# A compact table for the first MAX8 of a two-stage top-16 selection

## The chip, the cores and the metric

The kernel runs on one core of one Trainium2 chip. The metric is the device time of one execution in microseconds (us), here the median of several runs. A core has five engines that run their own instruction streams and wait for one another through semaphores: TensorE (PE in the profile), VectorE (DVE), ScalarE (ACT), GpSimd (POOL) and SyncE (SP), which issues the transfers here.

## The reference

Only the second half matters for the change. For each of 3327 rows and each of 8 heads, two lists of 128 similarities are ranked, and the 16 largest of each are kept (`sx`, `sy`). All 256 sums of one of the first and one of the second are formed, and the 16 largest sums select experts.

```
sx, ix = jax.lax.top_k(sim[0], TOPK)           # TOPK = 16, of 128 keys
sy, iy = jax.lax.top_k(sim[1], TOPK)
all_scores = (sx[..., :, None] + sy[..., None, :]).reshape(b, n, HEADS, TOPK * TOPK)
scores, pk_idx = jax.lax.top_k(all_scores, TOPK)
w_down = down_embed[pk_idx]; w_up = up_embed[pk_idx]
h = gelu(einsum('bnd,bnhkd->bnhk', x, w_down))
h = softmax(scores, axis=-1) * h
return einsum('bnhk,bnhkd->bnd', h, w_up)
```

Ahead of it a graph layer averages each row's neighbours through a 3327 x 3327 adjacency matrix, combines them with the row itself and adds the result to `x`.

## The kernel before, in words

The rows are cut into 26 tiles of 128 (T = 26; the last is shorter). The program is a hand-written software pipeline: each engine has a function `step(i, b, live)` that is called for i = 0 to T + 1 after a start-up part, and the order of the calls in it is the order of that engine's instructions. In step i, VectorE ranks tile i+1 and selects for tile i, TensorE aggregates neighbours for tile i+3 and computes similarities for tile i+1, and GpSimd works on tiles i-2 to i+4.

Both lists are sorted in descending order, so the sum of entry i of the first and entry j of the second can be among the 16 largest only if (i+1)(j+1) <= 16. These are S = 50 sums, called slots. GpSimd's `pairs` writes them for the 8 heads into `cand`, in seven additions, one for each rectangle of `RECTS`; the last of them raises the semaphore `cand_ready`. The experts' rows are gathered by slot too, so every later step works on 50 slots a head.

The ranking on VectorE is `rank(t, b, sb_, g)`, called with g = 0 to 3 for each tile, four lists of 128 at a time: four MAX8 (line 835) take the eight largest of each, four MATCH_REPLACE8 (line 840, each recorded with a MATCH_VALUE_LOAD) strike them out, and four MAX8 (line 845) take the next eight. The selection is `take(t, b, sb_, h0)`, called for the heads 0 to 3 and again for 4 to 7: four MAX8 over the first `TOP8` = 41 slots of `cand` (line 857; the slots that can be among the eight largest all lie there), four MATCH_REPLACE8 over 50 slots into `rem1` (line 862), four MAX8 over `rem1` (line 867), and four MATCH_REPLACE8 into `rem2` (line 872). The first `take` of a tile waits for `cand_ready`, the last instruction of the second raises `top_ready`.

In a middle step VectorE's order is rank 0, rank 1 (with the sum and reciprocal of the softmax of tile i-1 between), take heads 0 to 3, rank 2, take heads 4 to 7, rank 3. Between the parts of rank 3 it writes the neighbours' count and its reciprocal (lines 813 and 817) for tile i+3. ScalarE scales the aggregate by this reciprocal (line 590), and TensorE then turns it (line 1107).

GpSimd's order in a middle step is `fall_top(i-1)` (line 404, waits for `top_ready`), `mask_part(i+4)` (478), `pairs(i)` (388, waits for rank 3 of tile i, semaphore `ranked`), `residual(i+2)` (441, waits for ScalarE's `r`, line 600), `mean_of(i+2)`, `weigh(i-1)` (411), `rstd_of(i+2)`, `normalise_weights`, `sum_heads` and `scale_by_gelu` for i-1, `low_of_x2t(i+2)`, `fall(i)` (397, reads `cand`) and `finish(i-2)` (471).

After the last ranking, in step 25, the order on VectorE has nothing between rank 3 of tile 25 and the selection of tile 25 but the softmax sum of tile 24. Then come `fall_top(25)` on GpSimd, two exponentials and `taken` on ScalarE, `weigh_last` on VectorE (lines 904 to 912), two products on TensorE, and the last store.

Of the kernel before, what the change touches and what calls it, by code (L numbers as in the profile page):

```python
# [38 lines left out]
P = 128  # L39
D = 256  # L40
KD = D // P
HEADS, KEYS, TOPK = 8, 128, 16
# [6 lines left out]
RECTS = [(0, 1, 16), (1, 1, 8), (2, 1, 5), (3, 1, 4), (4, 1, 3), (5, 3, 2), (8, 8, 1)]  # L49
SLOTS = [(i0 + a) * TOPK + b for i0, ni, nj in RECTS for a in range(ni) for b in range(nj)]  # L50
S = len(SLOTS)
assert SLOTS == [i * TOPK + j for i in range(TOPK) for j in range(TOPK) if (i + 1) * (j + 1) <= TOPK]
TOP8 = 1 + max(n for n, s in enumerate(SLOTS) if (s // TOPK + 1) * (s % TOPK + 1) <= 8)


def graph_and_experts(nc, x, adj_t, wself_t, wnb_t, wcomb, bcols, bcomb, wq_t, keys_t, down_t, up, out):
# [13 lines left out]
    with ExitStack() as ctx:  # L70
        def sb(name, shape, dt=F32):
            return ctx.enter_context(nc.sbuf_tensor(name, shape, dt))
# [65 lines left out]
        rest = sb("rest", [P, 4, KEYS])  # L138
        s16 = sb("s16", [P, 2, 2, HEADS, TOPK])
        cand = sb("cand", [P, 2, HEADS, S])  # L140

        cvec = cand[0:1].rearrange("p b h s -> p (b h s)")[:, 0:3 * D].rearrange("p (n d) -> p n d", n=3)
        top = sb("top", [P, HEADS, TOPK])
# [83 lines left out]
        def at_least(eng, s, value):  # L227

            if value > 0:
                eng.wait_ge(s, value)  # L230
# [101 lines left out]
        def _(pool):  # L332
# [47 lines left out]
            def pairs(t, b):  # L380

                pool.wait_ge(ranked, 4 * t + 4)
                slot = 0
                for i0, ni, nj in RECTS:
                    o = cand[:, b, :, slot:slot + ni * nj].rearrange("p h (i j) -> p h i j", j=nj)
                    sx = s16[:, b, 0, :, i0:i0 + ni].rearrange("p h (i o) -> p h i o", o=1)
                    sy = s16[:, b, 1, :, 0:nj].rearrange("p h (o j) -> p h o j", o=1)
                    last = pool.tensor_tensor(o, sx.to_broadcast([P, HEADS, ni, nj]),  # L388
                                              sy.to_broadcast([P, HEADS, ni, nj]), ALU.add)
                    slot += ni * nj  # L390
                last.then_inc(cand_ready, 1)

            def fall(t, b):
# [87 lines left out]
            def step(i, b, live):  # L481
                if live(-1):
                    fall_top(i - 1)
                if live(4):
                    mask_part(i + 4, b)
                if live(0):
                    pairs(i, b)
                if live(2):
                    residual(i + 2, b)
                    mean_of(i + 2)  # L490
                if live(-1) and live(0):
                    weigh(i - 1)
                if live(2):
                    rstd_of(i + 2)
                if live(-1) and live(0):
                    normalise_weights(i - 1)
                    sum_heads(i - 1)
                    scale_by_gelu(i - 1, 1 - b)
                if live(2):
                    low_of_x2t(i + 2)  # L500
                if live(0):
                    fall(i, b)
                if i == T:
                    finish(i - 3, 1 - b)
                if live(-2) and not (i == T - 1):
                    finish(i - 2, b)
# [240 lines left out]
        def _(dve):  # L747
# [73 lines left out]
            def signal(ins, b):  # L821
                count[b] += 1
                ins.then_inc(steps[b], 1)
                return count[b]
# [27 lines left out]
            def take(t, b, sb_, h0, *others):  # L852

                hs = range(h0, h0 + 4)
                if h0 == 0:
                    dve.wait_ge(cand_ready, t + 1)
                n = {h: signal(dve.max(top[:, h, 0:8], cand[:, b, h, 0:TOP8]), sb_) for h in hs}  # L857
                if others:
                    others[0]()
                for h in hs:  # L860
                    dve.wait_ge(steps[sb_], n[h])
                    n[h] = signal(dve.match_replace(rem1[:, h], top[:, h, 0:8], cand[:, b, h], TAKEN), sb_)  # L862
                if others:
                    others[1]()
                for h in hs:
                    dve.wait_ge(steps[sb_], n[h])
                    n[h] = signal(dve.max(top[:, h, 8:16], rem1[:, h]), sb_)  # L867
                for h in hs:
                    if h == 0:
                        at_least(dve, taken_ready, t)  # L870
                    dve.wait_ge(steps[sb_], n[h])
                    last = dve.match_replace(rem2[:, h], top[:, h, 8:16], rem1[:, h], TAKEN)  # L872
                    if h < HEADS - 1:
                        signal(last, sb_)
                if h0 + 4 == HEADS:
                    last.then_inc(top_ready, 1)
# [37 lines left out]
            def step(i, b, live):  # L914
# [22 lines left out]
                if live(0):  # L937
                    take(i, b, b, 0)
                if live(1):
                    rank(i + 1, 1 - b, b, 2)  # L940
                if live(0):
                    take(i, b, b, 4)
# [336 lines left out]
```

## Time and profile before

| | us |
|---|---|
| median of 3 runs | 467.29 (466.82 to 467.65) |
| the profiled execution's own time | 466.25 |
| its span, from the first to the last instruction | 464.5 |
| busy, of the span: VectorE | 438.2 (94%) |
| TensorE products | 416.1 (90%) |
| ScalarE | 356.1 (77%) |
| GpSimd | 293.6 (63%) |
| granted TensorE clock, mean | 0.969 |

1.75 us of the profiled execution lie outside the span. Busy time says how much of the span an engine had an instruction in flight; an engine's instructions can overlap at their ends, so durations in a row do not add up to the time that the row takes. What an instruction costs its engine is read from one start to the next.

### The profile page before, as it was taken

Reading aid. Unit: us, or ns where it says so; the run is one execution under the profiler, and the core shown is the slowest. Engines: PE = TensorE matmul, PEld = TensorE weight load, DVE = VectorE, ACT = ScalarE, POOL = GpSimd, SP = SyncE. Lnnn points to the kernel's source line nnn. Section 1 sums busy time; section 2 is a strip of 40 time slices with the busy share of each in tenths; the row PEclk is TensorE's granted clock in tenths of the full one; section 3 lists DMA queues with packets and bytes.
Section 4 is the critical chain, followed back from the end, with each engine's and each line's share of the span. In section 5 each row is a group of like instructions: output and inputs, shape, how many; then the busy total and the mean of one; then the engine's idle time right before and its main releaser. Section 6 shows DMA issues by size and latency. Waiting matters only on the chain.

```text
span 464.5 us, 10812 instructions
## 1 busy us (share of the span) xinstructions
PE 416.1 (90%) x2659; PEld 285.1 (61%) x2659; DVE 438.2 (94%) x3113; ACT 356.1 (77%) x637; POOL 293.6 (63%) x625
## 2 busy tenths in 40 slices
PE   2799899999999999999999999999999999997412
PEld 2588556766676567666776667667766776673101
DVE  5876979999999999999999999999999999999983
ACT  3856548888888888898889888988898889846432
POOL 4656335657765776567756776677666866677552
PEclk9999999999999999999999999999999999998955
DMA  8996702245225532553245324542454241000001
GB/s 285 392 422 227 289 4 72 99 171 181 95 89 183 182 106 78 183 182 114 85 168 181 132 72 163 183 147 67 152 183 159 73 157 36 12 13 0 13 13 34
DMA packets 21069, 62.67 MB, mean 135 GB/s; under 512 B 2395, under 2 KB 16526, under 8 KB 17806
## 3 DMA queue, kind: packets, MB, share of 16 engines
q1 hardware_dynamic: 21006, 61.98, 38.4%
q8 instruction: 21, 0.34, 0.3%
q14 instruction: 42, 0.34, 0.2%
HBM read 55.42 MB, written 3.41 MB: 127 GB/s over the span
## 4 chain that ended last, share of the span: by engine, by line
DVE 38%; PE 22%; POOL 20%; issue 9%; ACT 7%; SPq 2%; DMA 2%; POOLq 0%; ACTq 0%; DVEq 0%
DVE rest L840 9%; DVE s L835 6%; DVE s L845 6%; POOL cand L388 5%; PE ob_bank L1117 5%; PE sim_ps L1142 5%; DVE rem L862 4%; DVE rem L872 4%; DVE top L867 3%; DVE top L857 2%; PE agg_ps L1091 2%; POOL mask L478 2%; PE agg_ps L1090 2%; POOL prob L416 2%; ACT inv L580 2%
## 5 line engine op out<-in xcount | busy, mean ns | idle before, releaser
L1091 PE MATMUL agg_ps<-hi,mask 128*128 128x257 f16 x650 | 146.7, 273 | 0.0
L1090 PE MATMUL agg_ps<-lo,mask 128*128 128x256 f16 x625 | 139.8, 273 | 0.0
L840 DVE MATCH_REPLACE8 rest<-s,sim_sb 128x128 f32<-128x128 f32 x416 | 110.0, 275 | 0.0
L835 DVE MAX8 s<-sim_sb 128x8 f32<-128x128 f32 x416 | 89.3, 276 | 1.0 <-ACT sim_sb L624 1.0
L845 DVE MAX8 s<-rest 128x8 f32<-128x128 f32 x416 | 89.6, 277 | 0.0
L624 ACT ACTIVATE sim_sb<-sim_ps,wsim_scale 128x512 f32<-128x512 f32 x104 | 70.8, 681 | 18.7 <-PE sim_ps L1142 18.6
L1142 PE MATMUL sim_ps<-wsim_hi,x2t_hi 128*128 128x512 f16 x208 | 79.8, 384 | 2.4 <-DVE wsim_lo L806 1.9
L1142 PE MATMUL sim_ps<-wsim_lo,x2t_hi 128*128 128x512 f16 x208 | 79.4, 382 | 0.0
L1091 PEld LDWEIGHTS agg_ps<-hi,mask 128*128 128x128 f16 x650 | 65.1, 100 | 7.7
L1090 PEld LDWEIGHTS agg_ps<-lo,mask 128*128 128x128 f16 x625 | 61.2, 98 | 7.1 <-issue 0.2
L1142 PE MATMUL sim_ps<-wsim_hi,x2t_lo 128*128 128x512 f16 x208 | 62.3, 381 | 0.0
L441 POOL TENSOR_TENSOR x<-r,x_cur 128x256 f32<-128x256 f32 x25 | 19.2, 767 | 67.5 <-ACT r L600 67.5
L388 POOL TENSOR_TENSOR cand<-s 128x64 f32<-128x64 f32 (+5 forms) x182 | 47.0, 295 | 19.4 <-DVE s L845 19.3
L580 ACT ACTIVATE inv<-raw 128x1280 bf16<-128x1280 int32 x44 | 53.2, 1257 | 0.0
L586 ACT ACTIVATE mask<-inv 128x2560 f16<-128x2560 bf16 x22 | 51.7, 2350 | 0.0
L1117 PE MATMUL ob_bank<-wab,lhs 128*128 128x256 f32 x200 | 49.9, 392 | 0.0
L1117 PEld LDWEIGHTS ob_bank<-wab,lhs 128*128 128x128 f32 x200 | 35.9, 189 | 6.9
L872 DVE MATCH_REPLACE8 rem<-top,rem 128x50 f32<-128x50 f32 x208 | 38.1, 195 | 0.2 <-issue 0.2
L862 DVE MATCH_REPLACE8 rem<-top,cand 128x50 f32<-128x50 f32 x208 | 38.1, 195 | 0.0
L1142 PEld LDWEIGHTS sim_ps<-wsim_hi,x2t_hi 128*128 128x128 f16 x208 | 20.4, 98 | 26.6 <-issue 8.9
L1142 PEld LDWEIGHTS sim_ps<-wsim_hi,x2t_lo 128*128 128x128 f16 x208 | 20.3, 98 | 25.0 <-POOL x2t_lo L465 0.7
L840 DVE MATCH_VALUE_LOAD rest<-s,sim_sb 128x8 f32 x416 | 32.8, 79 | 0.0
(144 smaller groups left out, 806.2 us busy)
## 6 DMA issues: line engine op xcount, KB each, us to landing
raw<-in_adj_t SPq DMA_DIRECT2D x25, 1664.0 KB, 7.4
x_cur<-in_x SPq DMA_DIRECT2D x25, 128.0 KB, 7.0
out_x<-out_sb SPq DMA_DIRECT2D x25, 128.0 KB, 6.3
xs_cur<-xs SPq DMA_DIRECT2D x24, 128.0 KB, 7.3
xs<-in_x SPq DMA_DIRECT2D x3, 768.0 KB, 7.2
x<-in_wq_t SPq DMA_DIRECT2D x4, 512.0 KB, 10.9
raw<-in_adj_t SPq DMA_DIRECT2D x2, 832.0 KB, 8.3
x<-in_keys_t SPq DMA_DIRECT2D x4, 256.0 KB, 11.6
```

What stands on the lines that cost most here:

```text
L388: last = pool.tensor_tensor(o, sx.to_broadcast([P, HEADS, ni, nj]), sy.to_broadcast([P, HEADS, ni, nj]), ALU.add)
L580: act.activation(inv[:, r], raw[:, b, r], ACT.Relu, bias=1.0, scale=-1.0).then_inc(inv_ready, 1)
L624: act.activation(sim_sb[:, b, 4 * g:4 * g + 4], sim_ps[g % 2][:], ACT.Copy, scale=wsim_scale[:, 2:3]).then_inc(sim_ready, 1)
L835: done = [signal(dve.max(best[k][:, 0:8], sim_sb[:, b, q]), sb_) for k, q in enumerate(rows)]
L840: done[k] = signal(dve.match_replace(rest[:, k], best[k][:, 0:8], sim_sb[:, b, q], TAKEN), sb_)
L845: last = dve.max(best[k][:, 8:16], rest[:, k])
L862: n[h] = signal(dve.match_replace(rem1[:, h], top[:, h, 0:8], cand[:, b, h], TAKEN), sb_)
L872: last = dve.match_replace(rem2[:, h], top[:, h, 8:16], rem1[:, h], TAKEN)
L1090: pe.matmul(agg_ps[b][:, 0:D], mask[:, b, c], lo[:, c], start=False, stop=False)
L1091: mm = pe.matmul(agg_ps[b][:, 0:D + 1], mask[:, b, c], hi[:, c, 0:D + 1], start=(c == 0), stop=(c == T - 1))
L1117: mm = pe.matmul(ob_ps, lhs4[:, q], wab[:, q], start=False, stop=(q == 3))
L1142: mm = pe.matmul(sim_ps[g % 2][:].rearrange("p a k -> p (a k)"), lhs[:, k], rhs[:, k, g * 512:(g + 1) * 512], start=(n == 0), stop=(n == l ...
```

## The change

`pairs` now writes, after its seven additions into `cand`, four more into a new table `first`, which holds for each head only the 20 sums with (i+1)(j+1) <= 8: rectangles of 1x8, 1x4, 2x2 and 4x1. `cand_ready` is raised by the last of the eleven. The first MAX8 of the selection reads the 20 columns of `first` instead of the first 41 of `cand`. Everything else still reads `cand`.

```diff
-TOP8 = 1 + max(n for n, s in enumerate(SLOTS) if (s // TOPK + 1) * (s % TOPK + 1) <= 8)
+FIRST_RECTS = [(0, 1, 8), (1, 1, 4), (2, 2, 2), (4, 4, 1)]
+FIRST = sum(ni * nj for _, ni, nj in FIRST_RECTS)
...
+        first = sb("first", [P, 2, HEADS, FIRST])
...
             def pairs(t, b):
 
                 pool.wait_ge(ranked, 4 * t + 4)
-                slot = 0
-                for i0, ni, nj in RECTS:
-                    o = cand[:, b, :, slot:slot + ni * nj].rearrange("p h (i j) -> p h i j", j=nj)
...
+                for table, rects in ((cand, RECTS), (first, FIRST_RECTS)):
+                    slot = 0
+                    for i0, ni, nj in rects:
+                        o = table[:, b, :, slot:slot + ni * nj].rearrange("p h (i j) -> p h i j", j=nj)
+                        sx = s16[:, b, 0, :, i0:i0 + ni].rearrange("p h (i o) -> p h i o", o=1)
+                        sy = s16[:, b, 1, :, 0:nj].rearrange("p h (o j) -> p h o j", o=1)
+                        last = pool.tensor_tensor(o, sx.to_broadcast([P, HEADS, ni, nj]),
+                                                  sy.to_broadcast([P, HEADS, ni, nj]), ALU.add)
+                        slot += ni * nj
                 last.then_inc(cand_ready, 1)
...
-                n = {h: signal(dve.max(top[:, h, 0:8], cand[:, b, h, 0:TOP8]), sb_) for h in hs}
+                n = {h: signal(dve.max(top[:, h, 0:8], first[:, b, h]), sb_) for h in hs}
```

On GpSimd, in a middle step, this stood from the last part of the mask to the residual (`s` are the ranked lists, `x` the table of residual rows; the shape is that of what is written):

```order
L478 TENSOR_SCALAR mask<-raw 128x768 [waits agg_done,raw_loaded_odd]
L388 TENSOR_TENSOR cand<-s 128x8x16 [waits ranked]
L388 TENSOR_TENSOR cand<-s 128x8x8
L388 TENSOR_TENSOR cand<-s 128x8x5
L388 TENSOR_TENSOR cand<-s 128x8x4
L388 TENSOR_TENSOR cand<-s 128x8x3
L388 TENSOR_TENSOR cand<-s 128x8x6
L388 TENSOR_TENSOR cand<-s 128x8x8
L441 TENSOR_TENSOR x<-r,x_cur 128x256 [waits x_loaded_odd,r1_ready]
```

and this stands there in the changed kernel, whose lines are numbered four higher from here on:

```order
L482 TENSOR_SCALAR mask<-raw 128x768 [waits agg_done,raw_loaded_odd]
L392 TENSOR_TENSOR cand<-s 128x8x16 [waits ranked]
L392 TENSOR_TENSOR cand<-s 128x8x8
L392 TENSOR_TENSOR cand<-s 128x8x5
L392 TENSOR_TENSOR cand<-s 128x8x4
L392 TENSOR_TENSOR cand<-s 128x8x3
L392 TENSOR_TENSOR cand<-s 128x8x6
L392 TENSOR_TENSOR cand<-s 128x8x8
L392 TENSOR_TENSOR first<-s 128x8x8
L392 TENSOR_TENSOR first<-s 128x8x4 x3
L445 TENSOR_TENSOR x<-r,x_cur 128x256 [waits x_loaded_odd,r1_ready]
```

Four additions over 64, 32, 32 and 32 elements a partition stand between the old seven and the residual; no order of old instructions changes.

In the last step of the pipeline GpSimd has no mask and no residual left. From the pairs of tile 25 to the end of its part for tile 24, before:

```order
L388 TENSOR_TENSOR cand<-s 128x8x8
L411 TENSOR_TENSOR sel<-e,taken 128x400 [waits taken_ready,e1_ready]
L416 TENSOR_TENSOR prob<-sel,zrec 128x400 [waits zrec_ready,pool_step]
L425 TENSOR_TENSOR sel<-prob 128x200 [waits pool_step]
L427 TENSOR_TENSOR sel<-sel 128x100 [waits pool_step]
L429 TENSOR_TENSOR coef<-sel 128x50 [waits pool_step]
L435 TENSOR_TENSOR w<-coef,gelu_all 128x50 [waits gelu_ready,wt_done,pool_step]
L397 TENSOR_TENSOR below<-cand 128x400 [waits cand_ready,e1_ready]
L404 TENSOR_TENSOR drop<-top 128x128 [waits top_ready,e16_ready]
```

and now:

```order
L392 TENSOR_TENSOR first<-s 128x8x8
L392 TENSOR_TENSOR first<-s 128x8x4 x3
L415 TENSOR_TENSOR sel<-e,taken 128x400 [waits taken_ready,e1_ready]
L420 TENSOR_TENSOR prob<-sel,zrec 128x400 [waits zrec_ready,pool_step]
L429 TENSOR_TENSOR sel<-prob 128x200 [waits pool_step]
L431 TENSOR_TENSOR sel<-sel 128x100 [waits pool_step]
L433 TENSOR_TENSOR coef<-sel 128x50 [waits pool_step]
L439 TENSOR_TENSOR w<-coef,gelu_all 128x50 [waits gelu_ready,wt_done,pool_step]
L401 TENSOR_TENSOR below<-cand 128x400 [waits cand_ready,e1_ready]
L408 TENSOR_TENSOR drop<-top 128x128 [waits top_ready,e16_ready]
```

The four additions now stand ahead of the whole series that ends in `below` and `drop` of tile 25, and ahead of the signal for VectorE's selection of tile 25.

## Rows read from the trace of the kernel before

**Rows 1.** The page's first part, busy time of each engine and instructions:
```profile
PE 416.1 (90%) x2659; PEld 285.1 (61%) x2659; DVE 438.2 (94%) x3113; ACT 356.1 (77%) x637; POOL 293.6 (63%) x625
```

**Rows 2.** Busy time by stretch: columns PE, PEld, DVE, ACT, POOL, clock, DMA:
```profile
200.00:215.30 15.30, 15.09 (x99) 10.35 (x98) 15.30 (x118) 13.39 (x25) 10.38 (x24) 1.00 0.41 139
```

**Rows 3.** Who waited for whom over the span: us in total, times, longest:
```profile
POOL x L441 <- ACT r L600: 67.5, 25, 4.2
...
PEld tp_ps L1107 <- ACT aggn L590: 17.2, 25, 1.0
...
DVE top L857 <- POOL cand L388: 1.4, 1, 1.4
```

**Rows 4.** VectorE by time in one middle step: start, us, operation, count:
```profile
202.11 0.85 DVE L835 MAX8 s<-sim_sb 128x8 f32<-128x128 f32 x4
202.88 0.07 DVE L840 MATCH_VALUE_LOAD rest<-s,sim_sb 128x8 f32 x1
...
203.91 0.86 DVE L845 MAX8 s<-rest 128x8 f32<-128x128 f32 x4
204.69 0.85 DVE L835 MAX8 s<-sim_sb 128x8 f32<-128x128 f32 x4
...
206.50 0.27 DVE L881 TENSOR_REDUCE zsum<-e 128x8 f32<-128x128 f32 x1
...
212.42 0.49 DVE L857 MAX8 top<-cand 128x8 f32<-128x41 f32 x4
212.83 0.07 DVE L862 MATCH_VALUE_LOAD rem<-top,cand 128x8 f32 x1
...
213.54 0.54 DVE L867 MAX8 top<-rem 128x8 f32<-128x50 f32 x4
213.99 0.07 DVE L872 MATCH_VALUE_LOAD rem<-top,rem 128x8 f32 x1
```

**Rows 5.** GpSimd by time in the same step:
```profile
202.27 1.81 POOL L388 TENSOR_TENSOR cand<-s 128x128 f32<-128x128 f32 x7 [0.53 <-DVE s L845]
206.69 0.73 POOL L441 TENSOR_TENSOR x<-r,x_cur 128x256 f32<-128x256 f32 x1 [2.62 <-ACT r L600]
```

**Rows 6.** GpSimd's groups, two forms of the additions (busy, mean ns):
```profile
L388 POOL TENSOR_TENSOR cand<-s 128x64 f32<-128x64 f32 x52 | 15.8, 305 | 0.0
L388 POOL TENSOR_TENSOR cand<-s 128x32 f32<-128x32 f32 x26 | 6.6, 254 | 0.0
```

**Rows 7.** The page's group of all of these additions:
```profile
L388 POOL TENSOR_TENSOR cand<-s 128x64 f32<-128x64 f32 (+5 forms) x182 | 47.0, 295 | 19.4 <-DVE s L845 19.3
```

**Rows 8.** TensorE by time in the same step, ahead of the aggregate's transpose:
```profile
200.96 0.38 PE L1142 MATMUL sim_ps<-wsim_lo,x2t_hi 128*128 128x512 f16 x1
201.18 0.59 PE L1142 MATMUL sim_ps<-wsim_hi,x2t_lo 128*128 128x512 f16 x2
201.98 0.44 PE L1107 MATMUL tp_ps<-ident,aggn 128*128 128x128 f32 x2 [0.21 <-ACT aggn L590]
```

**Rows 9.** VectorE by time after the last ranking:
```profile
455.81 0.58 DVE L904 TENSOR_TENSOR sel<-e,taken 128x400 f32<-128x400 f32 x1 [0.71 <-ACT taken L652]
...
457.03 0.79 DVE L908 TENSOR_TENSOR sel<-prob 128x200 f32<-128x200 f32 x1
457.85 0.26 DVE L909 TENSOR_TENSOR sel<-sel 128x100 f32<-128x100 f32 x1
```

**Rows 10.** GpSimd by time in that stretch:
```profile
447.08 1.80 POOL L388 TENSOR_TENSOR cand<-s 128x128 f32<-128x128 f32 x7 [2.13 <-DVE s L845]
...
452.64 0.85 POOL L397 TENSOR_TENSOR below<-cand 128x400 f32<-128x400 f32 x1
453.73 0.40 POOL L404 TENSOR_TENSOR drop<-top 128x128 f32<-128x128 f32 x1 [0.24 <-DVE rem L872]
...
456.87 0.72 POOL L471 TENSOR_TENSOR out_sb<-up_keep,x 128x256 f32<-128x256 f32 x1 [2.06 <-ACT up_keep L657]
```

More of the change, by code:

```diff
@@ L52 @@
 assert SLOTS == [i * TOPK + j for i in range(TOPK) for j in range(TOPK) if (i + 1) * (j + 1) <= TOPK]
-TOP8 = 1 + max(n for n, s in enumerate(SLOTS) if (s // TOPK + 1) * (s % TOPK + 1) <= 8)
+FIRST_RECTS = [(0, 1, 8), (1, 1, 4), (2, 2, 2), (4, 4, 1)]
+FIRST = sum(ni * nj for _, ni, nj in FIRST_RECTS)
+assert FIRST == sum((i + 1) * (j + 1) <= 8 for i in range(TOPK) for j in range(TOPK))
 def graph_and_experts(nc, x, adj_t, wself_t, wnb_t, wcomb, bcols, bcomb, wq_t, keys_t, down_t, up, out):
@@ L382, in pairs @@
                 pool.wait_ge(ranked, 4 * t + 4)
-                slot = 0
-                for i0, ni, nj in RECTS:
-                    o = cand[:, b, :, slot:slot + ni * nj].rearrange("p h (i j) -> p h i j", j=nj)
[L386 to L390, printed above, removed]
+                for table, rects in ((cand, RECTS), (first, FIRST_RECTS)):
[7 more added lines that the diff above has]
+                        slot += ni * nj
                 last.then_inc(cand_ready, 1)
```

## The prediction

> **What bounds the kernel now.** I read the busy times first: VectorE is busy for 438.2 of 464.5 us, TensorE for 416.1, GpSimd for 293.6 [rows 1]. Such shares average over stages, so the second view is the busy time by stretch. In a middle step, 15.30 us long, VectorE is busy for all 15.30, TensorE for 15.09 and GpSimd for 10.38 at full clock [rows 2]. Two engines look full, and the list of waits separates them: TensorE's weight loader waits 25 times, 17.2 us in all, for the scaled aggregate of line 590, which hangs on a reciprocal in VectorE's order, while VectorE's only wait in the steps that select is one of 1.4 us, for the pair sums [rows 3]. So VectorE sets the period from the first selection to the last ranking, and TensorE follows it. GpSimd has gaps: 67.5 us of waits for `r` [rows 3]. The third view is the time line of one step on VectorE and GpSimd [rows 4, 5], and the fourth that of the end of the program, where the engines wait for one another in turn [rows 9, 10].
>
> **Removed: 21 columns from each of 208 MAX8.** The start-to-start time of four MAX8 up to the next instruction is 202.88 - 202.11 = 0.77 us at 128 columns, 213.99 - 213.54 = 0.45 us at 50 and 212.83 - 212.42 = 0.41 us at 41 [rows 4]. From 128 to 50 columns that is 0.32 us for 4 x 78 columns, 1.03 ns each; from 50 to 41 it is 0.04 us for 36 columns, 1.1 ns each, with the rounding of 0.01 us on either end. The line has no bend down to 41. At 20 columns it gives 0.41 - 4 x 21 x 0.00103 = 0.324 us, so 0.087 us for each half of a selection and 0.173 us for each tile. No row has a MAX8 of 20 columns. The bounds from the nearest rows are these: below, nothing is saved, if 41 columns already cost the least that a MAX8 can; above, a MAX8 would cost no more than an 8-column MATCH_VALUE_LOAD is in flight, 0.07 us against 0.103 us [rows 4], which saves 8 x 0.033 = 0.26 us a tile. I take 0.173, since the 41 and 50 column rows, the nearest of the same operation, lie on the line.
>
> The saving is VectorE's own time as long as its next instruction does not wait. The MATCH_REPLACE8 of the first head needs the first MAX8's result. That MAX8 is in flight for 0.49 - 3 x 0.103 = 0.18 us, and three more starts of 0.081 us lie between, 0.24 us from its start to the last one's and 0.32 to the load. So that wait stays covered. For the 25 selections of tiles 0 to 24 the saving is 25 x 0.173 = 4.3 us.
>
> **What would be late next.** With VectorE's period at 15.30 - 0.17 = 15.13 us, the next limit is TensorE. Products of 512 columns start some 0.21 us apart: one is in flight for 0.38, two for 0.59. The last two ahead of the transpose of line 1107 start at 201.18 and 201.39; the next start would be due at 201.60 or so, and the transpose comes at 201.98 [rows 8]. So some 0.37 us of a step are lost and TensorE alone would need about 14.93, less than 15.13. This cover is 0.2 us larger than what the change asks for; if it were gone, the gain would stop where it ends.
>
> **Added: four additions on GpSimd, 26 times.** Their forms are in the trace: 64 elements take 305 ns and 32 elements 254 ns [rows 6], in all 0.305 + 3 x 0.254 = 1.067 us. Successive additions overlap: seven of mean 295 ns [rows 7] would take 2.065 us one behind the other and take 1.81 [rows 5], 0.042 us less for each of six joints. Four more joints make 1.067 - 0.17 = 0.90 us. The bound above is 1.07 us, without overlap; the one below 0.73 us, with twice the overlap. I take 0.90, as the same operation's own joints give it.
>
> The Trainium skill ("GPSIMD Engine Reference", Elementwise — side-by-side cycle accounting) gives a two-input operation some 2.6 cycles an element at 1.2 GHz. An estimate by that page is 2.17 ns for each of 160 new elements, 0.35 us beside the fixed part, where the rows' slope of (305 - 254) / 32 = 1.6 ns gives 0.26 us; by the page the group would be 0.99 us and the end of the program 0.09 us later. The measured slope decides.
>
> In a middle step the additions of `cand` end at 202.27 + 1.81 = 204.08 and the residual starts only at 206.69, after 2.62 us of waiting for `r` [rows 5]. The new ones end at 204.98 and eat 0.90 of that. Behind them on GpSimd stand the residual and all that follows, and none of it moves. VectorE's selection, which waits for the later `cand_ready`, begins only behind the sum at 206.50 [rows 4], over 1.5 us after. So they cost nothing in 25 of 26 tiles; if that cover were gone they would cost up to 0.90 us a tile. The waits of GpSimd for `r`, 2.7 us in the mean over 25 [rows 3], say that all steps have this cover.
>
> **The end of the program has no cover.** For tile 25, VectorE stands idle for 1.4 us [rows 3] until the additions of 447.08 to 448.88 have ended [rows 10], and its MAX8 comes right behind. There the new additions come in front of it: +0.90 us, and the selection itself is 0.17 us shorter, so its end, and `drop` behind it, come 0.73 us later. GpSimd reaches `drop` too late or in time by little: `below` ends at 452.64 + 0.85 = 453.49 and would end at 454.39, and `drop`, now at 453.73, is wanted at 454.46 [rows 10]. That is 0.07 us of cover, so no new wait, and at most a few hundredths if it fails. From `drop` on, ScalarE, VectorE, TensorE and the store follow in a chain unchanged in length.
>
> One thing in that chain could change its length. VectorE's addition of 200 columns takes 0.79 us, though the one of 400 takes 0.58 and the one of 100 takes 0.26 [rows 9], so some 0.37 was to be expected; it lies across GpSimd's `out_sb` of 456.87 to 457.59 [rows 10]. The Trainium skill ("SBUF — State Buffer", Who interferes with whom) says that a VectorE instruction with two SBUF inputs and a GpSimd instruction that reads SBUF shut each other out, the later one fully. The trace agrees here with 0.42 us. Both hang on the same ScalarE series behind `drop` and shift together, so I cost it at nothing; if they came apart, 0.42 us would be won.
>
> **The sum.** -4.3 for 25 selections, +0.73 at the end: -3.6 us. The span of 464.5 becomes 460.9, the profiled execution's 466.25 becomes 462.6. The median of the runs is 1.04 above that execution; the same difference against it gives 467.29 - 3.6 = 463.7 us, or 0.8% less.
>
> **Rivals.**
>
> *Another engine stops the gain.* TensorE is busy for 15.09 of 15.30 us [rows 2], and if that were a true floor, 0.21 us a tile could be saved, still enough for 0.173. If the waiting ahead of line 1107 is only the 0.21 us that its row names [rows 8] and half of it is the cost of the hand-over itself, 0.1 us a tile is left: 25 x 0.1 = 2.5, less 0.73 at the end (the last two tiles gain in full, which adds 0.15), 465.4 us. Against it speaks the start-to-start reading of 0.37 us.
>
> *A MAX8 has a floor at about 41 columns.* Nothing is saved, the end costs 0.90: 468.2 us, just inside what counts as no change. For it: no narrower MAX8 stands in the trace. Against it: 50 to 41 still follows the line.
>
> *GpSimd's additions slow VectorE down.* This is the one that ends on the other side. Every tile has 0.90 us of new GpSimd work beside VectorE's ranking; if each blocked VectorE, 25 x 0.90 = 22.5 us would be added to the -3.6, giving 486. It decides from 0.18 us a tile (25 x 0.18 = 4.5 against -3.6 is +0.9), a fifth of the additions; at 0.25 us a tile the time is 467.29 - 3.6 + 6.25 = 469.9 us. For it speaks only the 0.42 us at the program's end. Against it: four MAX8 and four MATCH_REPLACE8 with the old additions beside them take 203.91 - 202.11 = 1.80 us, and the same with GpSimd waiting take 206.50 - 204.69 = 1.81 us [rows 4, 5]. The skill's sentence of above names two-input instructions; MAX8 and MATCH_REPLACE8 read one table, which fits these rows.
>
> *A MAX8 of 20 columns is cheaper than the line.* At the upper bound, 25 x 0.26 = 6.5 are saved against 0.90 - 0.26 = 0.64 at the end, 461.4 us; TensorE's 0.37 us a step would allow it. Against it speaks, again, that there is no bend down to 41.
>
> **How the numbers follow.** The forecast has 0.73, the engine that stops the gain 0.12, the floor 0.06, the slowed VectorE 0.05, the cheaper MAX8 0.04. A change of 0.2%, 0.93 us, is about what runs of this kernel can tell from none. Forecast and cheaper MAX8 are faster, of the stopped gain 0.10 are (its gain runs from all to little); with the rest of it and most of the floor no change has 0.07, and slower has 0.06, the slowed VectorE and a little of the floor. The range runs from 462.6, a saving of 0.21 us a tile, to 466.0, which takes in most of the stopped gain.
>
> **What would show it.** The new MAX8 rows: four in 0.32 us start to start, some 0.16 us in flight each. The middle step, from one reciprocal of line 821 to the next: 15.13 us. Still no wait of VectorE in it; TensorE's wait for the aggregate near half of its 17.2 us. GpSimd's eleven additions in 2.71 us and its wait for `r` some 1.7 us instead of 2.6. VectorE's wait before the last selection 2.3 us instead of 1.4. Ranking steps over 1.82 us beside the additions would prove the third rival, a period above 15.2 with waits on VectorE the first, a period of 15.3 without them the second.

## The result and the profile after

| | us |
|---|---|
| before, median of 6 runs beside the changed kernel | 467.0 |
| changed, median of 6 | 463.36 (462.96 to 463.63) |
| ratio | 0.9919, 95% interval 0.9906 to 0.9932 |
| span of the profiled execution, before and changed | 464.5, 461.6 |

The changed kernel is 3.64 us faster; 3.6 was forecast. In a later set of runs on one chip it was again 0.9923 of the kernel before (0.991 to 0.9935).

In the middle step VectorE's order is now this (start, us, operation, count), to be read beside [rows 4]. Four MAX8 of 20 columns take 211.91 - 211.59 = 0.32 us, where the four of 41 took 0.41. From one reciprocal of line 821 to the next it is 215.67 - 200.53 = 15.14 us:

```profile
200.53 0.15 DVE L821 RECIPROCAL rdeg<-deg 128x1 f32<-128x1 f32 x1
...
206.73 0.18 DVE L890 RECIPROCAL zrec<-zsum 128x8 f32<-128x8 f32 x1
206.83 0.37 DVE L861 MAX8 top<-first 128x8 f32<-128x20 f32 x4
...
211.59 0.40 DVE L861 MAX8 top<-first 128x8 f32<-128x20 f32 x4
211.91 0.07 DVE L866 MATCH_VALUE_LOAD rem<-top,cand 128x8 f32 x1
...
215.67 0.15 DVE L821 RECIPROCAL rdeg<-deg 128x1 f32<-128x1 f32 x1
```

GpSimd in the same step, beside [rows 5]. The table is complete at 203.31 + 0.92 = 204.23, the first MAX8 that reads it starts 2.6 us later, and the residual still waits, now for 1.72 us instead of 2.62:

```profile
201.53 1.81 POOL L392 TENSOR_TENSOR cand<-s 128x128 f32<-128x128 f32 x7 [0.35 <-DVE s L849]
203.31 0.92 POOL L392 TENSOR_TENSOR first<-s 128x64 f32<-128x64 f32 x4
205.95 0.73 POOL L445 TENSOR_TENSOR x<-r,x_cur 128x256 f32<-128x256 f32 x1 [1.72 <-ACT r L604]
```

The step by engine (PE, PEld, DVE, ACT, POOL, clock, DMA share, GB/s) and the waits over the span, beside [rows 2, 3]. VectorE is still busy without a gap and has one wait in the steps that select, the last:

```profile
200.00:215.14 15.14, 15.11 (x100) 10.36 (x99) 15.14 (x117) 13.51 (x25) 11.28 (x28) 1.00 0.42 139
...
POOL x L445 <- ACT r L604: 46.1, 25, 3.6
...
PEld tp_ps L1111 <- ACT aggn L594: 13.2, 25, 0.8
...
DVE top L861 <- POOL first L392: 2.3, 1, 2.3
```

The end of the program on GpSimd, beside [rows 10]. The additions of tile 25 begin at 443.52 and `drop` follows at 450.88, 7.36 us later; before it was 453.73 - 447.08 = 6.65. `below` runs up to 450.82 and no wait is listed ahead of `drop`. The last MATCH_REPLACE8 of VectorE, whose result `drop` needs, starts 450.88 - 450.55 = 0.33 us ahead of it (next to last line below); before it was 453.73 - 453.39 = 0.34 (last line, from the kernel before), with 0.24 us of waiting listed. So `drop` still follows VectorE:

```profile
443.52 1.80 POOL L392 TENSOR_TENSOR cand<-s 128x128 f32<-128x128 f32 x7 [2.13 <-DVE s L849]
445.27 0.94 POOL L392 TENSOR_TENSOR first<-s 128x64 f32<-128x64 f32 x4
...
449.97 0.85 POOL L401 TENSOR_TENSOR below<-cand 128x400 f32<-128x400 f32 x1
450.88 0.40 POOL L408 TENSOR_TENSOR drop<-top 128x128 f32<-128x128 f32 x1
...
450.55 0.19 DVE L876 MATCH_REPLACE8 rem<-top,rem 128x50 f32<-128x50 f32 x1
...
453.39 0.19 DVE L872 MATCH_REPLACE8 rem<-top,rem 128x50 f32<-128x50 f32 x1
```

All profiled executions can be cut at the same two points: the first MAX8 of the selection of tile 0, and the start of the last tile's pair sums. The stretch ahead of the first holds the loads. It varied between 69.5 and 70.7 us over all kernels and does not hang on the change: its lowest value, 69.50, came once without the additions (before) and once with them (last sums on VectorE). It was 0.85 us longer in the changed kernel's profile than in the one before, which is why the two spans differ by only 2.9 us. The middle runs from one point to the other and holds 25 selections; the end runs from the second point to the end of the span. In us:

| kernel | first MAX8 | pair sums of tile 25 | middle | end |
|---|---|---|---|---|
| before | 69.50 | 447.08 | 377.58 | 17.4 |
| changed | 70.35 | 443.52 | 373.17 | 18.1 |
| additions alone | 70.35 | 447.94 | 377.59 | 18.3 |
| narrow MAX8 alone | 70.13 | 443.30 | 373.17 | 17.2 |
| last tile from the full table | 70.66 | 443.83 | 373.17 | 17.4 |
| additions twice | 70.55 | 443.75 | 373.20 | 19.5 |
| additions four times | 70.44 | 446.92 | 376.48 | 20.7 |
| 8 columns | 70.10 | 440.82 | 370.72 | 17.1 |
| both MAX8 of 8 columns | 69.77 | 435.31 | 365.54 | 17.1 |
| last sums on VectorE | 69.50 | 442.62 | 373.12 | 17.0 |
| the same, tight | 70.03 | 443.17 | 373.14 | 16.9 |

So 377.58 - 373.17 = 4.41 us came from the middle, 0.176 for each of 25 tiles, and 0.7 went back at the end.

### The profile page after: what moved, and what is told of

The parts are those of the page before. It is cut to its first block, busy times and chain, and to the rows that moved or that the text cites. A ratio compares the mean times of both kernels' runs of the same rounds, so it can differ in the third digit from the quotient of the medians.

```text
span 461.6 us, 10916 instructions
## 1 busy us (share of the span) xinstructions
PE 416.2 (90%) x2659; PEld 286.5 (62%) x2659; DVE 433.7 (94%) x3113; ACT 358.4 (78%) x637; POOL 315.8 (68%) x729
## 4 chain that ended last, share of the span: by engine, by line
DVE 82%; PE 10%; issue 2%; POOL 2%; SPq 2%; DMA 1%; ACT 1%; POOLq 0%; DVEq 0%; ACTq 0%
DVE rest L844 23%; DVE s L839 17%; DVE s L849 15%; DVE rem L866 8%; DVE rem L876 8%; DVE top L871 5%; DVE top L861 3%; PE sim_ps L1037 2%; DMA e<-in_bcomb 1%; PE tp_ps L1019 1%; PE sim_ps L1146 1%; PE agg_ps L1095 1%; PE agg_ps L1094 1%; DVE zsum L885 1%; DVE wsim_lo L810 1%
## 5 line engine op out<-in xcount | busy, mean ns | idle before, releaser
L844 DVE MATCH_VALUE_LOAD rest<-s,sim_sb 128x8 f32 x416 | 36.3, 87 | 0.0
```

Source lines behind the costliest of these rows:

```text
L844: done[k] = signal(dve.match_replace(rest[:, k], best[k][:, 0:8], sim_sb[:, b, q], TAKEN), sb_)
```

## The experiments

### The two halves of the change, each alone

```diff
 # additions alone, from the changed kernel
-n = {h: signal(dve.max(top[:, h, 0:8], first[:, b, h]), sb_) for h in hs}
+n = {h: signal(dve.max(top[:, h, 0:8], cand[:, b, h, 0:41]), sb_) for h in hs}
```

> The four additions into the compact table are written, but the first MAX8 of the selection still reads 41 columns of the full table. The prediction's terms: nothing in the middle, since GpSimd waits for r behind them, and +0.90 us at the end of the program: 0.9 us slower than the kernel before, and 4.5 us slower than the changed one. If the additions slow VectorE's ranking (third rival), the middle step is longer than 15.31 us and the time grows by 25 times that: at least 4.5 us more at the point where that rival decides.

467.57 us, 1.0013 of the kernel before (1.0004 to 1.0022), so 0.2 to 1.0 us slower. The middle is 377.59 us long, as before to the hundredth. The four MAX8 and four MATCH_REPLACE8 beside GpSimd's additions take 204.78 - 202.97 = 1.81 us (start of the first MAX8 to that of the next four), where they took 1.80 in the kernel before:

```profile
202.97 0.86 DVE L839 MAX8 s<-sim_sb 128x8 f32<-128x128 f32 x4
...
204.78 0.87 DVE L849 MAX8 s<-rest 128x8 f32<-128x128 f32 x4
```

At the end `drop` comes 455.48 - 447.94 = 7.54 us behind the start of the pair sums, 0.89 more than before:

```profile
447.94 1.80 POOL L392 TENSOR_TENSOR cand<-s 128x128 f32<-128x128 f32 x7 [2.13 <-DVE s L849]
...
455.48 0.40 POOL L408 TENSOR_TENSOR drop<-top 128x128 f32<-128x128 f32 x1 [0.24 <-DVE rem L876]
```

So the additions cost nothing in the middle and 0.89 us once (the times of the runs, 0.2 to 1.0 us slower, agree), and the rival in which they slow VectorE is out.

```diff
 # narrow MAX8 alone, from the kernel before
-n = {h: signal(dve.max(top[:, h, 0:8], cand[:, b, h, 0:TOP8]), sb_) for h in hs}
+n = {h: signal(dve.max(top[:, h, 0:8], cand[:, b, h, 0:20]), sb_) for h in hs}
```

> No compact table; the first MAX8 of the selection reads the first 20 columns of the full table instead of 41, so it misses some of the sums that can be among the eight largest. This is the saving alone. By the line through the rows: 26 tiles x 0.173 = 4.5 us faster than before, 0.8 us faster than the changed kernel, four MAX8 in 0.32 us. If a MAX8 had a floor near 41 columns: no change.

462.31 us, 0.99 of the kernel before (0.9882 to 0.9918): 4.7 us faster, where 4.5 were expected. The middle is 373.17, the changed kernel's. The two halves do not touch each other: the saving is all in one, the cost all in the other.

### Where the end pays

```diff
 # from the changed kernel
-for table, rects in ((cand, RECTS), (first, FIRST_RECTS)):
+for table, rects in ((cand, RECTS), (first, FIRST_RECTS))[:1 if t == T - 1 else 2]:
...
+src = cand[:, b, :, 0:41] if t == T - 1 else first[:, b]
```

> As the changed kernel, but for the last tile the compact table is left out and the MAX8 reads 41 columns of the full one. If the end pays for the additions (0.90 us there, 0.17 saved), this is 0.73 us faster than the changed kernel and 4.3 to 4.4 faster than before; VectorE's wait before the last selection is back from 2.3 to 1.4 us. If the end is set by something else, it equals the changed kernel. GpSimd's series up to the fall of tile 25 was in line with VectorE within 0.1 us in the changed kernel, so 0.1 us either way is open.

462.04 us, 0.9896 (0.9879 to 0.9914), 4.95 us faster than before where 4.3 to 4.4 were expected; the interval, 4.0 to 5.7 us, takes both in. The traces say it more closely. The end is back at 17.4 us, `drop` comes 450.48 - 443.83 = 6.65 us behind the start of the pair sums as before the change, and VectorE's wait is back at 1.38, with the middle of the changed kernel:

```profile
443.83 1.80 POOL L392 TENSOR_TENSOR cand<-s 128x128 f32<-128x128 f32 x7 [2.13 <-DVE s L849]
...
445.67 0.51 DVE L862 MAX8 top<-cand 128x8 f32<-128x41 f32 x4 [1.38 <-POOL cand L392]
...
450.48 0.40 POOL L408 TENSOR_TENSOR drop<-top 128x128 f32<-128x128 f32 x1 [0.23 <-DVE rem L877]
```

The last tile has all of the cost.

### How thick the cover in the middle is

```diff
 # additions twice: one spare table; four times: three, of 16 bits
+spare = [sb(f"spare{n}", [P, 2, HEADS, FIRST]) for n in range(1)]
...
-for table, rects in ((cand, RECTS), (first, FIRST_RECTS)):
+for table, rects in [(cand, RECTS), (first, FIRST_RECTS)] + [(x, FIRST_RECTS) for x in spare]:
```

> As the changed kernel, with the four additions written once more into a spare table that nobody reads, ahead of the signal. Cover theory: GpSimd's wait for r in the middle step falls from 1.72 to 0.8 us, the step stays at 15.14 us, and only the end pays another 0.90: 2.8 us faster than before. If GpSimd's work slows VectorE, the step grows with each 0.9 us of it, and the rank beside it takes more than its 1.80 us.

464.39 us, 0.995 (0.9934 to 0.9966): 2.6 us faster than before, where 2.8 were expected. The middle stays at 373.20; the wait for `r` falls to 0.83 us in a middle step, and the end grows to 19.5. As the cover theory had it.

> As the changed kernel, with the four additions written three times more into spare tables (16 bit) that nobody reads, some 2.7 us of GpSimd work a tile ahead of the signal. This exceeds the 1.72 us wait for r by 1.0 us. If this wait is all the cover there is, the residual comes 1.0 us late in each step and the step grows by up to that: up to 25 us slower than the changed kernel. If the next wait, 1.30 us for ScalarE's squares, covers the rest, the middle step stays at 15.14 us and only the end pays, 2.7 us: some 1 us faster than before (466.0).

469.01 us, 1.004 (1.0027 to 1.0052): slower than before by 1.8 us and than the changed kernel by 5.65. Neither theory had this. The end paid 2.6, as expected, but the middle grew by 3.3 us, 0.13 a tile, and not by 25. The step shows where. First GpSimd, then VectorE, and last the same MATCH_VALUE_LOAD in the changed kernel:

```profile
202.75 1.80 POOL L393 TENSOR_TENSOR cand<-s 128x128 f32<-128x128 f32 x7 [0.49 <-DVE s L850]
204.51 0.93 POOL L393 TENSOR_TENSOR first<-s 128x64 f32<-128x64 f32 x4
205.39 2.70 POOL L393 TENSOR_TENSOR spare<-s 128x64 f16<-128x64 f32 x12
208.05 0.72 POOL L446 TENSOR_TENSOR x<-r,x_cur 128x256 f32<-128x256 f32 x1
...
210.51 0.19 POOL L459 TENSOR_SCALAR veps<-square_sum 128x1 f32<-128x1 f32 x1 [0.44 <-ACT junk L610]
...
207.95 0.18 DVE L891 RECIPROCAL zrec<-zsum 128x8 f32<-128x8 f32 x1
208.13 0.42 DVE L862 MAX8 top<-first 128x8 f32<-128x20 f32 x4
208.47 0.07 DVE L867 MATCH_VALUE_LOAD rem<-top,cand 128x8 f32 x1
...
207.12 0.07 DVE L866 MATCH_VALUE_LOAD rem<-top,cand 128x8 f32 x1
```

The residual no longer waits at all, and comes 208.05 - 202.75 = 5.30 us behind the start of the pair sums instead of 205.95 - 201.53 = 4.42, so 0.9 us late. Yet the wait for ScalarE's squares (1.30 us in the changed kernel) takes that up with 0.44 to spare, as the second theory had it. What ran out is the other cover, VectorE's own: the signal comes at 205.39 + 2.70 = 208.09, and the MAX8 starts at 208.13, 0.18 behind the reciprocal instead of 0.10. In the changed kernel the selection had 2.6 us of cover and the spare additions take 2.7. These 0.08 us are one part of the 0.13. The other is in the four MAX8 themselves, which take 208.47 - 208.13 = 0.34 us up to the load where they took 207.12 - 206.83 = 0.29 when they started right behind the reciprocal. A wait of 0.08 us is not listed as one; only the start-to-start times show it.

### Where the line and TensorE's margin end

```diff
 # 8 columns, from the kernel before; the second run also cuts the other MAX8
-dve.max(top[:, h, 0:8], cand[:, b, h, 0:TOP8])
+dve.max(top[:, h, 0:8], cand[:, b, h, 0:8])
...
-dve.max(top[:, h, 8:16], rem1[:, h])
+dve.max(top[:, h, 8:16], rem1[:, h, 0:8])
```

> No compact table; the first MAX8 of the selection reads only 8 columns of the full one, so it returns the first eight sums and not the eight largest. By the line, 33 columns less are 0.034 us each, 0.27 us a tile: four MAX8 in 0.27 us, a middle step of 15.04 us, 7.1 us faster than before. If a MAX8 has a floor between 20 and 8 columns, the step stays at 15.14 and the gain at 4.5 us. TensorE's margin of 0.37 us a step is not used up by this.

Both kernels leave out sums that a MAX8 would have to read, so they select wrong experts; they serve for timing alone.

459.68 us, 0.9841 (0.9827 to 0.9854): 7.5 us faster, where 7.1 were expected. Four MAX8 of 8 columns take 210.67 - 210.40 = 0.27 us, and the middle says 6.86 / 25 = 0.274 us a tile:

```profile
210.40 0.39 DVE L857 MAX8 top<-cand 128x8 f32<-128x8 f32 x4
210.67 0.10 DVE L862 MATCH_VALUE_LOAD rem<-top,cand 128x8 f32 x1
```

There is no floor: from 128 down to 8 columns it is (0.77 - 0.27) / (4 x 120), the same 1.03 to 1.04 ns a column within the rounding.

> No compact table; both MAX8 of the selection read 8 columns, so neither returns the largest. VectorE's own work falls by 0.27 + 8 x 42 x 0.00103 = 0.62 us a tile, to 14.69. This asks where the next engine stops the gain (first rival). By the start-to-start reading TensorE needs 14.93 us: the step stops there, some 25 x 0.38 = 9.5 plus 0.6 at the end, about 10 us faster than before, and VectorE waits for the aggregation or the similarities in each step. If its floor is the 15.09 us of its busy time: 15.1 us a step, some 6 us faster. If nothing stops it: 14.69 us a step and 16 us faster.

454.26 us, 0.9727 (0.9714 to 0.974): 12.9 us faster, where about 10 were expected. VectorE's own work would have allowed 14.69 us a step; the step is 211.54 - 196.64 = 14.90. TensorE has no gap left ahead of the transpose of line 1107: it starts 198.03 - 197.59 = 0.44 us behind the last two products of 512 columns, where that was 201.98 - 201.18 = 0.80 before [rows 8]. VectorE now waits for it, too shortly to be listed: the count of neighbours in line 813, which reads the aggregate, starts 210.42 - 209.53 = 0.89 us behind the MAX8 ahead of it, where it was 215.48 - 214.70 = 0.78 in the kernel before:

```profile
196.64:211.54 14.90, 14.90 (x100) 10.40 (x99) 14.88 (x118) 13.26 (x25) 10.24 (x24) 1.00 0.42 142
...
PEld tp_ps L1107 <- ACT aggn L590: 5.9, 25, 0.3
...
197.59 0.59 PE L1142 MATMUL sim_ps<-wsim_hi,x2t_lo 128*128 128x512 f16 x2
198.03 0.38 PE L1107 MATMUL tp_ps<-ident,aggn 128*128 128x128 f32 x2
...
209.53 0.87 DVE L835 MAX8 s<-sim_sb 128x8 f32<-128x128 f32 x4
210.42 0.16 DVE L813 TENSOR_SCALAR deg<-agg_ps 128x1 f32<-128x1 f32 x1
```

This is the point where TensorE stops the gain. The start-to-start reading of [rows 8] had said 14.93, the busy time of [rows 2] 15.09. But it does not stop it everywhere, and so the total came out larger than expected: the middle is 12.04 us shorter, where 25 x 0.41 is 10.3. Cut at the reciprocals of line 817, five of the first seven steps run at VectorE's own pace, in 14.69 to 14.77 us, and only from the eighth on is each of them 14.88 to 14.90. One of the early ones:

```profile
92.88:107.58 14.70, 14.70 (x99) 10.33 (x98) 14.70 (x118) 12.91 (x24) 9.90 (x23) 1.00 0.39 135
```

Against the kernel before, the first seven of these steps give 4.0 us, the next sixteen 6.85 (0.43 each), and the stretch behind the last reciprocal, where there is nothing left to aggregate, 1.2. Why TensorE comes through the early steps in 14.70 us is not shown.

### A shorter end

VectorE stands idle where GpSimd writes the last tile's sums. It can write them itself:

```diff
 # from the kernel that takes the last tile from the full table
+def last_pairs():      # on VectorE, ahead of the last selection
+    dve.wait_ge(ranked, 4 * t + 4)
+    dve.wait_ge(below_ready, t - 1)
+    # the seven additions of pairs(), by dve.tensor_tensor
```

> As the kernel that takes the last tile from the full table, but VectorE, idle there, writes the seven additions of the last tile itself. By its own rows (0.06 us and 1.03 ns a column) they take 7 x 0.06 + 400 x 0.00104 = 0.84 us instead of GpSimd's 1.81, and GpSimd's series ahead of the drop starts 1.8 us earlier: about 1.0 us faster than with GpSimd, 461.0 us. But VectorE's additions have two inputs, as has GpSimd's product of 1.03 us that now starts beside them: if these shut each other out, as the 200-column addition at the end suggests, up to 1.0 us of it is lost and the two kernels are equal.

461.96 us, 0.9889 (0.9875 to 0.9902), the end 17.0 us long. It beats the kernel before and the changed one. Over the one it started from (462.04) the times of the runs show no difference; by the traces it gained 0.4 us at the end, and not 1.0:

```profile
442.62 0.99 DVE L903 TENSOR_TENSOR cand<-s 128x128 f32<-128x128 f32 x7
443.53 0.28 DVE L886 TENSOR_REDUCE zsum<-e 128x8 f32<-128x128 f32 x1
443.91 0.20 DVE L891 RECIPROCAL zrec<-zsum 128x8 f32<-128x8 f32 x1
444.03 0.46 DVE L862 MAX8 top<-cand 128x8 f32<-128x41 f32 x4
...
443.71 1.03 POOL L415 TENSOR_TENSOR sel<-e,taken 128x400 f32<-128x400 f32 x1 [3.18 <-ACT taken L656]
...
448.54 0.19 DVE L877 MATCH_REPLACE8 rem<-top,rem 128x50 f32<-128x50 f32 x1
448.88 0.40 POOL L408 TENSOR_TENSOR drop<-top 128x128 f32<-128x128 f32 x1 [0.52 <-DVE rem L877]
```

`drop` comes at 448.88, 6.26 us behind the start of the additions, where it was 6.65. The additions took 443.53 - 442.62 = 0.91 us, near the 0.84 of the estimate. GpSimd's product was held up by ScalarE's `taken` until 443.71, after they had ended, so the two never met and the question of two-input instructions beside each other was not put. What was missed is the softmax sum and the reciprocal of tile 24. With GpSimd writing, they lay in VectorE's wait and cost nothing; now they stand between the additions and the MAX8, 0.50 us.

```diff
 # the sum and the reciprocal of tile 24 go behind the first MAX8 and MATCH_REPLACE8
-take(i, b, b, 0)
+take(i, b, b, 0, lambda: sum_top(i - 1), lambda: one_over_sum(i - 1))
```

> As the kernel in which VectorE writes the last tile's sums, but the softmax sum and the reciprocal of tile 24 are no longer ahead of the last selection: they stand behind its first four MAX8 and behind the next four MATCH_REPLACE8. There the MAX8 started 0.50 us after the softmax sum (443.53 to 444.03), 0.2 of which was waiting between the sum and its reciprocal. The end should be 0.2 to 0.3 us shorter, if GpSimd's series for tile 24, which needs the reciprocal, still ends before the drop (it had 0.52 us to spare): 461.7 us, 5.4 us faster than before and 1.6 faster than the changed kernel. If GpSimd's series sets the end, no difference to VectorE's plain version (462.0).

This kernel also lets the additions wait for `drop` of tile 24, which costs nothing: they start 0.93 us behind the MAX8 ahead of them in both versions.

461.89 us, 0.9892 (0.9877 to 0.9907), the same within what can be told. The expected 0.2 to 0.3 us did not come: `drop` is 449.36 - 443.17 = 6.19 us behind the start of the additions, 0.07 earlier than in the version above. VectorE's first MAX8 now starts 1.02 us behind its additions' start instead of 1.41, but the sum and the reciprocal still take their time further on, and its last MATCH_REPLACE8 starts 449.00 - 443.17 = 5.83 us behind instead of 448.54 - 442.62 = 5.92. So VectorE itself won only 0.09. GpSimd waits for the later reciprocal, and its series then runs up to `drop` without a gap:

```profile
443.17 0.99 DVE L904 TENSOR_TENSOR cand<-s 128x128 f32<-128x128 f32 x7
444.19 0.51 DVE L862 MAX8 top<-cand 128x8 f32<-128x41 f32 x4
...
449.00 0.20 DVE L877 MATCH_REPLACE8 rem<-top,rem 128x50 f32<-128x50 f32 x1
...
445.85 0.86 POOL L420 TENSOR_TENSOR prob<-sel,zrec 128x400 f32<-128x400 f32 x1 [0.58 <-DVE zrec L891]
...
448.55 0.85 POOL L401 TENSOR_TENSOR below<-cand 128x400 f32<-128x400 f32 x1
449.36 0.40 POOL L408 TENSOR_TENSOR drop<-top 128x128 f32<-128x128 f32 x1
```

The expectation's second case, GpSimd's series setting the end, is there, but holds back only the last 0.02 us: `drop` starts 0.36 us behind VectorE's last MATCH_REPLACE8, where 0.34 was enough.

> The changed kernel once more, beside the others on one chip: 463.4 us, 0.9919 of the kernel before. The table waits ahead of the first selection vary with the loads at the start; the stretch from the first selection's MAX8 to the last tile's pair sums should again be 373.2 us, and from there to the end 18.1.

463.28 us; middle 373.18, end 18.0. So the versions with the last sums on VectorE are 1.4 us faster than the change. The simpler one, which only leaves the compact table out for the last tile, is 1.3 us faster (463.36 - 462.04), and the times do not tell the three apart.

## Why the prediction was right, point by point

- **The saving.** The line from 128 over 50 to 41 columns gave 0.324 us for four MAX8 of 20; 0.32 was measured, and the middle gives 0.176 a tile for 0.173. The run of 8 columns shows that the line, and not the nearest row alone, was the right ground: the upper bound of the prediction, a MAX8 of 0.07 us, is what 8 columns cost.
- **The next engine.** TensorE's own need was put at 14.93 us a step; the run that takes more from VectorE stops at 14.90 from the eighth step on; that its earlier steps go down to 14.70 was not foreseen. The rival that took half of the waiting for a hand-over is out. One number went wrong here: TensorE's listed wait for the aggregate was to fall to about half of 17.2 us, and fell to 13.2. 25 x 0.173 = 4.3 taken from 17.2 would have said it.
- **The additions.** 0.90 us was forecast for the four, 0.89 is what they add to the last wait. The slope of the rows held; the estimate by the Trainium skill ("GPSIMD Engine Reference", Elementwise — side-by-side cycle accounting), 0.99 us, was a little high.
- **The cover in the middle.** Right: no change in the middle with the additions alone. But the prediction had two covers, and leaned on the one for `r` as the evidence that all steps are covered. That one is not the limit: behind it lies the wait for the squares. The cover that runs out first is VectorE's selection; the prediction had put it at over 1.5 us beyond the four additions, and it is 2.6.
- **The end.** +0.73 was forecast, from 0.90 and -0.17; `drop` comes 0.71 later. GpSimd's series comes up to it in time, as the 0.07 us of cover said: `drop` starts 450.88 - 449.97 = 0.91 us behind `below`, where GpSimd alone needs 449.36 - 448.55 = 0.81 (the tight version above). So 0.1 us of cover was left, and nothing was lost there.
- **The collision in the chain at the end** stayed where it was. The addition of 200 columns again takes 0.79 us beside GpSimd's `out_sb`:

```profile
454.02 0.72 POOL L475 TENSOR_TENSOR out_sb<-up_keep,x 128x256 f32<-128x256 f32 x1 [2.06 <-ACT up_keep L661]
...
454.18 0.79 DVE L912 TENSOR_TENSOR sel<-prob 128x200 f32<-128x200 f32 x1
```

  That these two shut each other out (the Trainium skill, "SBUF — State Buffer", Who interferes with whom) fits all these profiles, but no run here takes one of them away, so for this pair it is argued, not shown.

## What to carry to other kernels

Read an engine's cost from start to start, at three widths, and extend the line. Durations overlap, so their sum is not the cost: four MAX8 of 41 columns, 0.182 us each in flight, cost 0.41 us. Work moved onto an engine with gaps costs nothing as long as its reader has more than that much else to do (here 0.90 + 2.6 = 3.5 us in the middle), and is paid for where the reader has nothing else to do, which in this pipeline is the last tile. So price the last step apart from the middle and leave the extra work out there. An instruction that costs nothing because it lies in a wait begins to cost when the wait is taken away.

## What the runs showed of the hardware

A MAX8 of f32 costs VectorE about 0.06 us and 1.03 ns for each column it reads, with no floor down to 8 columns (0.27 us for four). TensorE's busy time, whose ends are modelled, was 15.09 of 15.30 us, then 15.11 of 15.14, and at last 14.90 of 14.90: near the full share it is no measure of the margin left. GpSimd's two-input addition costs 1.6 ns an element of a partition and some 0.2 us fixed, and did not slow MAX8 or MATCH_REPLACE8 beside it by more than 0.01 us in 1.8.
